# LayerNorm by ScalarE's Sqrt, bias products beside the first evacuation, and a few orders changed, in a graph layer kernel

## The chip, the cores and the metric

One Trainium2 chip, all 8 cores, each with 4 of the 32 graphs; no core talks to another. The time is the device time of the slowest core, in microseconds (us), a median over executions.

## The reference, cut to what matters

For x of shape (32, 256, 128) and a 0/1 adjacency adj of (32, 256, 256), all in float32:

```
h  = max((x - mean) / sqrt(var + 1e-5), 0)                # over the 128 features
c  = relu(bn1(conv1d(h, 1 tap)));  c = bn2(conv1d(c, 17 taps))
x_conv = relu(c + h)
s  = h @ w_se.T + b_se;  A = exp(-|s_n - s_m|^2) * adj
msg = relu(h @ w_msg.T + b_msg);  x_nmp = A @ msg
gi = [x_conv, x_nmp] @ w_ih.T + b_ih;  gh = h @ w_hh.T + b_hh
r, z = sigmoid(gi_r + gh_r), sigmoid(gi_z + gh_z);  n = tanh(gi_n + r * gh_n)
out = x + (1 - z) * n + z * h
```

## The kernel before, in words

A core holds 1024 tokens: 8 tiles of 128 tokens, in two halves of four. Every engine has its instructions written out by hand in one order; semaphores alone tie the engines together, so the order in the code is the order on each queue.

**The norm.** x comes in four groups of two tiles (`xt`), groups 0 and 2 issued by SyncE (SP, L187), 1 and 3 by ScalarE (ACT, L231), behind which ACT issues the row of message biases (`brow`, two equal rows, L233). VectorE (DVE) takes statistics of each tile (`norm_stats`, L355), aggregates them per half (`norm_moments`, L361), adds epsilon (`var_eps`, L365) and negates the mean (L366). GpSimd (POOL) raises var_eps to the power -1/2 (`rstd`, L216). Of the first half DVE applies the norm to tiles 0 and 1 (`norm_apply`, L369), ACT to tiles 2 and 3 in two steps (`centre`, L236, and `scaled`, L240); of the second half DVE takes three tiles and ACT one. DVE takes the statistics and moments of both halves ahead of its first application.

**TensorE (PE) until the wide convolution.** It starts with products of a tile of ones with itself (`warm`, L602), whose result nobody reads: 13, then 1 behind the statistics, 1 behind var_eps and 2 behind rstd. Each f32 product of the code shows as two records. Then: the transposes of half 0 (L611), two products that put the message bias into both lots of messages (`message_bias`, L619, which need `brow_parts`: the row rounded, its rounding error, by L442, L444 and L447 on DVE), the first convolution of half 0 (L616, which needs h from ACT's evacuation, L244), the transposes of half 1, two lots of messages (L626), the first convolution of half 1, the points of the affinity (L635), two more lots of messages.

**The wide convolution** of 17 taps is done on four interleaved phases of the nodes, with sums of taps and differences of phases. Its first products (`plain_group`, L597, f32) need the first difference (`dif0`, L474, from conv1's evacuation, L248) and tap sums (`tap_sum`, L385, from the filters `w2_raw`, one DMA of 1.1 MB, L189). The later ones (L592) are split: each operand is rounded to fp32r (`_hi`, mostly ACT) and the rest is taken as a second operand (`_lo`, mostly DVE), three products for each term.

**Then** distances (L653), their Exp on ACT (`affinity`, L253), the mask on DVE (L389), the aggregation, and the gates of the GRU: HID (from h), CON (from the convolution) and AGG (from the aggregate) parts of reset (two halves), candidate and update, tanh on ACT, and the rest on DVE up to four output DMAs (L196).

One table load of ACT serves the whole kernel.

Of the kernel before, what the change touches and what calls it, by code (L numbers as in the profile page):

```python
# [4 lines left out]
P = 128  # L5
# [27 lines left out]
WARM_UP, WARM_STATS, WARM_VAR, WARM_RSTD = 13, 1, 1, 2  # L33
# [15 lines left out]
def gnn_layer(nc, x_tok, x_chan, mask_t, first, bias_rows, w2, wg, out):  # L49
# [3 lines left out]
    with ctx:  # L53
# [3 lines left out]
        def sem(name):  # L57
# [6 lines left out]
        brow, brow_hi, brow_low_row = sb("brow", [P, P]), sb("brow_hi", [P, P], f32r), sb("brow_low_row", [P, P])  # L64
        brow_parts, ones_r = sb("brow_parts", [P, P], f32r), sb("ones_r", [P, P], f32r)
# [7 lines left out]
        minus_half = sb("minus_half", [P, TILES])  # L73
# [6 lines left out]
        var_eps, rstd = sb("var_eps", [P, TILES, 1]), sb("rstd", [P, TILES, 1])  # L80
# [32 lines left out]
        pool_chain, ident_set, half_set, ones_set, ones_r_set, pad_set = (  # L113
            sem(n) for n in ("pool_chain", "ident_set", "half_set", "ones_set", "ones_r_set", "pad_set"))
# [3 lines left out]
        st_done, mom_done, var_done, mean_done, rstd_done, xn_done, ctr_done, xa_done = (  # L118
            sem(n) for n in ("st_done", "mom_done", "var_done", "mean_done", "rstd_done", "xn_done", "ctr_done", "xa_done"))
# [21 lines left out]
        rh_done, brow_zero, brow_hi_done, brow_low_done, bias_set, e_done, nk_done, y_done = (  # L141
            sem(n) for n in ("rh_done", "brow_zero", "brow_hi_done", "brow_low_done", "bias_set", "e_done", "nk_done",
# [58 lines left out]
        def _(pool):  # L201
# [9 lines left out]
            minus_half1 = minus_half[:].unsqueeze(2)  # L211
            pool.wait_ge(half_set, 1)
            for k in range(2):
                at = half_tiles(k)
                pool.wait_ge(var_done, k + 1)
                pool.tensor_tensor(rstd[:, at], var_eps[:, at], minus_half1[:, at], ALU.pow).then_inc(rstd_done, 1)  # L216
            pool.wait_ge(affine_chain, 1)
            pool.tensor_tensor(scale_c[:], tmp_c[:], minus_half[:, 0:2], ALU.pow).then_inc(scale_pow, 1)
# [9 lines left out]
        def _(act):  # L228
            for g in (1, 3):
                at = slice(g * GROUP, (g + 1) * GROUP)  # L230
                act.dma_start(xt[:, at], x_tok[g]).then_inc(s_x[g], 16)  # L231
            act.wait_ge(brow_zero, 1)
            act.dma_start(brow[0:2], bias_rows).then_inc(s_row, 16)  # L233
# [53 lines left out]
            act.wait_ge(mean_done, 1)  # L287
            centre(2)
            centre(3)
            act.wait_ge(rstd_done, 1)  # L290
            scaled(2, 1)
            scaled(3, 2)
            act.wait_ge(mean_done, 2)
            centre(7)
            h_evac(0)
            act.wait_ge(rstd_done, 2)
            scaled(7, 3)
            h_evac(1)
# [37 lines left out]
            act.activation(wg_hi[:, CON:AGG + 1], wg_raw[:, CON:AGG + 1], ACT.Copy).then_inc(wg_hi_done, 1)  # L336
            for b in range(CORE_B):
                affinity(b)
# [12 lines left out]
        def _(dve):  # L351
# [6 lines left out]
            def norm_moments(k):  # L358
# [62 lines left out]
            dve.memset(brow[:], 0.0).then_inc(brow_zero, 1)  # L421
# [8 lines left out]
            dve.tensor_copy(ones_r[:], ones[:]).then_inc(ones_r_set, 1)  # L430
# [132 lines left out]
            for b in range(CORE_B):  # L563
                affinity(b)
# [20 lines left out]
        def _(pe):  # L585
# [103 lines left out]
            for q in range(2):  # L689
                messages(q, 0)  # L690
# [124 lines left out]
```

## Time and profile before

| what | us |
|---|---|
| median of 3 runs | 53.29 (53.02 to 53.31) |
| the profiled execution's own time | 52.83 |
| its span: core 4, the slowest, and all cores | 50.9, 50.5 to 50.9 |
| busy on core 4: PE, DVE, ACT, POOL | 45.7, 40.5, 25.1, 4.7 |

How to read it: the span goes from the first to the last instruction of a core; the device time also has what lies around it. A matmul's end is modelled, and weight loads run beside matmuls. The rows below give start, duration and, in brackets, the idle time of the engine ahead of an instruction and what ended it. Line numbers are those of the kernel before.

### The profile page before, as it was taken

The page shows a single profiled execution, that of the slowest core. Times are in us where ns is not written, and L with a number is a line of the kernel's source. Part 1 is how long each engine was busy: PE and PEld are TensorE (multiplying, and loading weights), DVE is VectorE, ACT ScalarE, POOL GpSimd, SP SyncE. Part 2 cuts the span into 40 slices and gives each one's busy share as a digit, 9 for nine tenths or more (in the row PEclk, how much of TensorE's full clock was granted, in tenths as well). Part 3 has the DMA queues.
Part 4 walks back from the last instruction along what each step waited for, and adds up shares of the span by engine and source line. Part 5 has one row for each costly group of instructions (what it writes and reads, how often), then busy time and mean ns, then how long its engine had stood idle before and what let it go on. Part 6 is the DMA issues. An engine that isn't in the chain of part 4 may idle for free.

```text
span 50.7 us, 802 instructions; the slowest of 8 cores (50.5 to 50.9 us)
## 1 busy us (share of the span) xinstructions
PE 45.2 (89%) x282; PEld 39.0 (77%) x282; DVE 40.7 (80%) x100; ACT 25.2 (50%) x45; POOL 4.7 (9%) x14
## 2 busy tenths in 40 slices
PE   1999997999799999999999999999999999999000
PEld 1999854764688888899987999988888878998000
DVE  3239999968999999999999899999592494899810
ACT  0270667186999981899102930435405505753300
POOL 4400787400000000000000000000000000000000
PEclk9999999999999999999999999999999999999999
DMA  0499799941389870000000000000000000001441
GB/s 0 119 289 154 194 310 310 281 169 62 71 316 310 268 278 16 0 0 0 0 0 0 0 0 0 13 0 0 0 0 0 0 0 0 0 0 65 141 151 56
DMA packets 1879, 4.53 MB, mean 89 GB/s; under 512 B 210, under 2 KB 1364, under 8 KB 1620
## 3 DMA queue, kind: packets, MB, share of 16 engines
q1 hardware_dynamic: 1584, 4.23, 27.8%
q10 hardware_dynamic: 292, 0.26, 1.8%
q8 instruction: 2, 0.03, 0.3%
q14 instruction: 1, 0.01, 0.1%
HBM read 3.97 MB, written 0.52 MB: 88 GB/s over the span
## 4 chain that ended last, share of the span: by engine, by line
PE 66%; DMA 19%; DVE 4%; SPq 2%; issue 2%; ACT 1%; DVEq 0%
PE bank L592 44%; PE bank L597 19%; DMA w_raw<-w 19%; PE bank L653 2%; SPq L187 2%; DVE w_sum L385 1%; DVE dif L474 1%; ACT tz L284 1%; DVE cand L412 1%; DVE final L418 1%; SPq L188 1%; DVEq L417 0%
## 5 line engine op out<-in xcount | busy, mean ns | idle before, releaser
L602 PE MATMUL bank<-ones 128*128 128x128 f32 x34 | 5.8, 341 | 1.1 <-DVE ones L420 1.0
L602 PEld LDWEIGHTS bank<-ones 128*128 128x128 f32 x34 | 5.4, 251 | 1.2 <-DVE ones L420 1.0
L597 PE MATMUL bank<-dif,w_sum 128*128 128x256 f32 x16 | 3.9, 384 | 0.3 <-DVE dif L474 0.3
L592 PE MATMUL bank<-xa_hi,wa_hi 128*128 128x256 f32 x14 | 4.0, 285 | 0.0
L592 PE MATMUL bank<-xa_lo,wa_hi 128*128 128x256 f32 x14 | 4.0, 285 | 0.0
L592 PE MATMUL bank<-xa_hi,wa_lo 128*128 128x256 f32 x14 | 4.0, 284 | 0.0
L253 ACT ACTIVATE bank<-bank 128x512 f32<-128x512 f32 x4 | 2.1, 590 | 3.4 <-PE bank L653 3.4
L597 PE MATMUL bank<-mask,msg 128*128 128x256 f32 x16 | 3.6, 379 | 0.0
L597 PEld LDWEIGHTS bank<-dif,w_sum 128*128 128x128 f32 x16 | 2.9, 188 | 0.8 <-issue 0.4
L592 PE MATMUL bank<-xb_hi,wb_hi 128*128 128x256 f32 x12 | 3.5, 294 | 0.0
L592 PE MATMUL bank<-xb_hi,wb_lo 128*128 128x256 f32 x12 | 3.4, 286 | 0.0
L592 PE MATMUL bank<-xb_lo,wb_hi 128*128 128x256 f32 x12 | 3.4, 286 | 0.0
L597 PEld LDWEIGHTS bank<-mask,msg 128*128 128x128 f32 x16 | 3.0, 190 | 0.4
L385 DVE TENSOR_TENSOR w_sum<-w_raw 128x512 f32<-128x512 f32 x4 | 2.7, 685 | 0.6 <-DMA w_raw<-w 0.6
L355 DVE BATCH_NORM_STATS2 stats<-xt 128x6 f32<-128x128 f32 x8 | 1.8, 282 | 1.6 <-DMA xt<-x_tok 1.6
L592 PE MATMUL bank<-h_hi,wg_hi 128*128 128x512 f32 (+1 forms) x8 | 3.1, 386 | 0.0
L257 ACT ACTIVATE xc_hi<-xc 128x512 fp32r<-128x512 f32 x2 | 1.3, 632 | 3.5 <-DVE xc L535 3.5
L274 ACT ACTIVATE tr<-bank,bias_c 128x512 f32<-128x512 f32 x2 | 1.4, 692 | 2.9 <-PE bank L592 2.9
L395 DVE SCALAR_TENSOR_TENSOR tr<-tr,ghn 128x512 f32<-128x512 f32 x2 | 1.4, 692 | 1.7 <-ACT tr L274 1.7
L592 PE MATMUL bank<-h_lo,wg_hi 128*128 128x512 f32 (+1 forms) x8 | 2.7, 340 | 0.0
L592 PE MATMUL bank<-xc_hi,wg_lo 128*128 128x512 f32 (+1 forms) x8 | 2.7, 340 | 0.0
L592 PE MATMUL bank<-h_hi,wg_lo 128*128 128x512 f32 (+1 forms) x8 | 2.7, 339 | 0.0
(127 smaller groups left out, 126.2 us busy)
## 6 DMA issues: line engine op xcount, KB each, us to landing
w_raw<-w SPq DMA_DIRECT2D x1, 1088.0 KB, 9.5
mask<-mask_t SPq DMA_DIRECT2D x1, 1024.0 KB, 7.1
wg_raw<-wg SPq DMA_DIRECT2D x1, 576.0 KB, 10.4
res<-x_chan SPq DMA_DIRECT2D x1, 512.0 KB, 8.4
out<-final SPq DMA_DIRECT2D x4, 128.0 KB, 1.9
xt<-x_tok ACTq DMA_DIRECT2D x2, 128.0 KB, 3.5
xt<-x_tok SPq DMA_DIRECT2D x2, 128.0 KB, 2.9
first_sb<-first SPq DMA_DIRECT2D x1, 160.0 KB, 5.9
```

Source lines behind the costliest of these rows:

```text
L187: sp.dma_start(xt[:, at], x_tok[g]).then_inc(s_x[g], 16)
L188: sp.dma_start(first_sb[:], first).then_inc(s_first, 16)
L253: act.activation(bank[B_DIST[b]][:], bank[B_DIST[b]][:], ACT.Exp).then_inc(exp_done, 1)
L257: act.activation(xc_hi[:, halves(2 - c)], xc[:, halves(2 - c)], ACT.Relu).then_inc(xch_done, 1)
L274: act.activation(tr[:, halves(1 - c)], bank[B_R[c]][:], ACT.Tanh, bias=bias_c[:, 2:3], scale=0.5)\
L355: last = dve.bn_stats(stats[:, t], xt[:, t])
L385: dve.tensor_tensor(w2_sum[:, k], w2_raw[:, a:a + 13:4], w2_raw[:, b:b + 13:4], ALU.add).then_inc(done, 1)
L395: dve.scalar_tensor_tensor(tr[:, at], tr[:, at], 1.0, ghn[:, at], ALU.add, ALU.mult).then_inc(rg_done, 1)
L592: last = pe.matmul(out_, w, x, start=first and q == 0, stop=last_ and q == len(pairs) - 1)
L597: last = pe.matmul(out_, w, x, start=q == 0, stop=q == len(terms) - 1)
L602: pe.matmul(bank[B_WARM][:, 0:P], ones[:], ones[:], start=True, stop=True)
L653: last = pe.matmul(bank[B_DIST[b]][:, m * N_NODE:(m + 1) * N_NODE], factor[at, 0, m * P:(m + 1) * P], factor[at, 1], start=True, stop=True)
```

## The change

- **Norm.** ACT computes `std = Sqrt(var + eps)` of a half as soon as its moments are there (`deviation`), with epsilon as a bias tile; DVE takes the reciprocal (`norm_scale`). POOL's power and `var_eps` go. In both halves DVE applies three tiles and ACT one. DVE's order: statistics 0 and 1, moments 0, statistics 2, scale 0, applications 0 to 2, the bias row, statistics 3, moments 1, and so on.
- **Tables.** A Sqrt of one column ahead of the rest, and an Exp of one column ahead of the affinities, so that each set of tables is loaded there.
- **Bias row.** Its DMA is issued second on ACT's queue and has 32 rows (two of bias, 30 of zeros); ACT rounds it (`brow_hi`) ahead of the first Sqrt; one DVE instruction makes minus the parts, and the products take minus ones.
- **TensorE.** Warm-up 10, 1 and 1 products in place of 13, 1, 1 and 2; the first lot of messages ahead of the second half's transposes; the gates' reset parts in the order HID 0, HID 1, CON 0, CON 1, AGG 0, AGG 1.
- **DVE.** `dif0` ahead of the tap sums; the rounding of h's second half later; the second base sum behind the affinities.

The diff without the declarations of buffers and semaphores:

```diff
@@ -30,7 +30,7 @@
 EPS = 1e-5
-WARM_UP, WARM_STATS, WARM_VAR, WARM_RSTD = 13, 1, 1, 2
+WARM_UP, WARM_STATS, WARM_MOMENTS = 10, 1, 1
 BANK = 512
...
@@ -208,14 +209,9 @@
-            minus_half1 = minus_half[:].unsqueeze(2)
             pool.wait_ge(half_set, 1)
-            for k in range(2):
-                at = half_tiles(k)
-                pool.wait_ge(var_done, k + 1)
-                pool.tensor_tensor(rstd[:, at], var_eps[:, at], minus_half1[:, at], ALU.pow).then_inc(rstd_done, 1)
             pool.wait_ge(affine_chain, 1)
-            pool.tensor_tensor(scale_c[:], tmp_c[:], minus_half[:, 0:2], ALU.pow).then_inc(scale_pow, 1)
+            pool.tensor_tensor(scale_c[:], tmp_c[:], minus_half[:], ALU.pow).then_inc(scale_pow, 1)
@@ -226,11 +222,18 @@
         def _(act):
-            for g in (1, 3):
+            def fetch_x(g):
                 at = slice(g * GROUP, (g + 1) * GROUP)
                 act.dma_start(xt[:, at], x_tok[g]).then_inc(s_x[g], 16)
-            act.wait_ge(brow_zero, 1)
-            act.dma_start(brow[0:2], bias_rows).then_inc(s_row, 16)
+
+            fetch_x(1)
+            act.dma_start(brow[0:FEAT], bias_rows).then_inc(s_row, 16)
+            fetch_x(3)
+
+            def deviation(k):
+                act.wait_ge(mom_done, k + 1)
+                act.activation(std[:, half_tiles(k)], moments[:, half_tiles(k), 1:2], ACT.Sqrt, bias=eps[:])\
+                    .then_inc(std_done, 1)
@@ -284,18 +287,19 @@
-            act.wait_ge(mean_done, 1)
-            centre(2)
-            centre(3)
-            act.wait_ge(rstd_done, 1)
-            scaled(2, 1)
-            scaled(3, 2)
-            act.wait_ge(mean_done, 2)
-            centre(7)
-            h_evac(0)
-            act.wait_ge(rstd_done, 2)
-            scaled(7, 3)
-            h_evac(1)
+
+            act.wait_ge(eps_set, 1)
+            act.activation(set_of_sqrt[:], eps[:], ACT.Sqrt)
+            act.wait_ge(s_row, 16)
+            act.wait_ge(brow_zero, 1)
+            act.activation(brow_hi[:], brow[:], ACT.Copy).then_inc(brow_hi_done, 1)
+            for k in range(2):
+                deviation(k)
+                act.wait_ge(mean_done, k + 1)
+                centre(HALF_TILES * k + 3)
+                act.wait_ge(rstd_done, k + 1)
+                scaled(HALF_TILES * k + 3, k + 1)
+                h_evac(k)
             act.wait_ge(affine_chain, 6)
@@ -334,6 +338,7 @@
             act.activation(wg_hi[:, CON:AGG + 1], wg_raw[:, CON:AGG + 1], ACT.Copy).then_inc(wg_hi_done, 1)
+            act.activation(set_of_exp[:], eps[:], ACT.Exp)
             for b in range(CORE_B):
@@ -362,8 +367,12 @@
                 at = half_tiles(k)
-                dve.tensor_scalar(var_eps[:, at], moments[:, at, 1:2], EPS, None, ALU.add).then_inc(var_done, 1)
                 dve.tensor_scalar(minus_mean[:, at], moments[:, at, 0:1], -1.0, None, ALU.mult).then_inc(mean_done, 1)
+
+            def norm_scale(k):
+                dve.wait_ge(std_done, k + 1)
+                dve.reciprocal(rstd[:, half_tiles(k)], std[:, half_tiles(k)]).then_inc(rstd_done, 1)
+                dve.wait_ge(rstd_done, k + 1)
@@ -418,7 +427,9 @@
             dve.memset(ones[:], 1.0).then_inc(ones_set, 1)
-            dve.memset(brow[:], 0.0).then_inc(brow_zero, 1)
+            dve.memset(eps[:], EPS).then_inc(eps_set, 1)
+            dve.memset(brow[FEAT:2 * FEAT], 0.0)
+            dve.memset(brow[2 * FEAT:P], 0.0).then_inc(brow_zero, 1)
             dve.memset(c1[:, :, :, 0:PAD], 0.0)
@@ -427,29 +438,25 @@
             dve.wait_ge(ones_set, 1)
-            dve.tensor_copy(ones_r[:], ones[:]).then_inc(ones_r_set, 1)
+            dve.tensor_scalar(minus_ones[:], ones[:], -1.0, None, ALU.mult).then_inc(minus_ones_set, 1)
             norm_stats(2)
+            norm_scale(0)
+            for t in (0, 1, 2):
+                norm_apply(t)
+            dve.wait_ge(brow_hi_done, 1)
+            dve.scalar_tensor_tensor(minus_brow[:], brow_hi[:].bitcast(f32), ident[:, 1:2], brow[:], ALU.mult, ALU.subtract)\
+                .then_inc(brow_set, 1)
             norm_stats(3)
             norm_moments(1)
-            dve.wait_ge(rstd_done, 1)
-            norm_apply(0)
-            norm_apply(1)
-            dve.wait_ge(s_row, 16)
-            dve.tensor_copy(brow_hi[:], brow[:]).then_inc(brow_hi_done, 1)
-            dve.wait_ge(brow_hi_done, 1)
-            dve.tensor_scalar(brow_low_row[:], brow_hi[:].bitcast(f32), ident[:, 1:2], None, ALU.mult)\
-                .then_inc(brow_low_done, 1)
-            dve.wait_ge(brow_low_done, 1)
-            dve.tensor_tensor(brow_parts[:], brow[:], brow_low_row[:], ALU.subtract).then_inc(bias_set, 1)
             dve.wait_ge(s_first, 16)
                 .then_inc(affine_chain, 1)
-            dve.wait_ge(rstd_done, 2)
+            norm_scale(1)
             for t in (4, 5, 6):
@@ -464,14 +471,13 @@
             h_lo_part(0)
-            h_hi_part(1)
+            dve.wait_ge(pad_set, 1)
+            dve.wait_ge(c1_act, 1)
+            dve.tensor_tensor(dif0[:], shifted(c1[:, 0], UC), twice(c1[:, 1, :, 0:UC]), ALU.subtract).then_inc(d0_done, 1)
             tap_sum(S23, 2, 3, s23_done)
-            dve.wait_ge(pad_set, 1)
-            dve.wait_ge(c1_act, 1)
-            dve.tensor_tensor(dif0[:], shifted(c1[:, 0], UC), twice(c1[:, 1, :, 0:UC]), ALU.subtract).then_inc(d0_done, 1)
             dve.wait_ge(s01_done, 1)
@@ -481,6 +487,7 @@
                 .then_inc(pab_done, 1)
+            h_hi_part(1)
             h_lo_part(1)
@@ -558,10 +565,10 @@
             base_sum(1)
-            base_sum(2)
             dve.wait_ge(s_mask, 16)
                 affinity(b)
+            base_sum(2)
             for c in (1, 2):
@@ -601,13 +608,13 @@
-            def transpose_x(k, by_act):
+            def transpose_x(k):
                 for q in range(HALF_TILES):
                     t = HALF_TILES * k + q
-                    if q < HALF_TILES - by_act:
-                        pe.wait_ge(xn_done, (0, 2)[k] + q + 1)
+                    if q < HALF_TILES - 1:
+                        pe.wait_ge(xn_done, (HALF_TILES - 1) * k + q + 1)
                     else:
-                        pe.wait_ge(xa_done, (0, 2)[k] + q - (HALF_TILES - by_act) + 1)
+                        pe.wait_ge(xa_done, k + 1)
                     last = pe.transpose(bank[B_TRANS[k]][:, q * P:(q + 1) * P], xt[:, t], ident[:])
@@ -616,7 +623,7 @@
             def message_bias(q):
-                pe.matmul(message_lot(q), ones_r[:], brow_parts[:].unsqueeze(1).to_broadcast([P, HALF_TILES, P]),
+                pe.matmul(message_lot(q), minus_ones[:], minus_brow[:].unsqueeze(1).to_broadcast([P, HALF_TILES, P]),
                           start=True, stop=False)
@@ -673,21 +680,19 @@
             warm(WARM_STATS)
-            pe.wait_ge(var_done, 1)
-            warm(WARM_VAR)
-            pe.wait_ge(rstd_done, 1)
-            warm(WARM_RSTD)
+            pe.wait_ge(mom_done, 1)
+            warm(WARM_MOMENTS)
             pe.wait_ge(ident_set, 1)
-            transpose_x(0, 2)
-            pe.wait_ge(ones_r_set, 1)
-            pe.wait_ge(bias_set, 1)
+            transpose_x(0)
+            pe.wait_ge(minus_ones_set, 1)
+            pe.wait_ge(brow_set, 1)
             for q in range(2):
             conv1(0)
-            transpose_x(1, 1)
-            for q in range(2):
-                messages(q, 0)
+            messages(0, 0)
+            transpose_x(1)
+            messages(1, 0)
             conv1(1)
@@ -746,16 +751,15 @@
-            reset_part(0, HID, hid, first=True)
+            for c in range(2):
+                reset_part(c, HID, hid, first=True)
             pe.wait_ge(wg_lo_done, 2)
-            pe.wait_ge(xcl_done, 1)
-            reset_part(0, CON, con)
-            reset_part(1, HID, hid, first=True)
+            for c in range(2):
+                pe.wait_ge(xcl_done, c + 1)
+                reset_part(c, CON, con)
             pe.wait_ge(agl_done, 2)
-            reset_part(0, AGG, agg, last_=True).then_inc(r_mm, 1)
-            pe.wait_ge(xcl_done, 2)
-            reset_part(1, CON, con)
-            reset_part(1, AGG, agg, last_=True).then_inc(r_mm, 1)
+            for c in range(2):
+                reset_part(c, AGG, agg, last_=True).then_inc(r_mm, 1)
             for c in range(2):
@@ -797,7 +801,7 @@
                                  np.zeros((P, FIRST_PAD), np.float32)], axis=1),
-        "bias_rows": np.broadcast_to(a["b_msg"], (2, P)),
+        "bias_rows": np.concatenate([np.stack([a["b_msg"]] * 2), np.zeros((FEAT - 2, P), np.float32)]),
         "w2": a["conv2_w"].transpose(1, 2, 0),
```

## Rows read from the trace of the kernel before

**Rows 1.** Spans and granted TensorE clock by core.

```profile
core 4: 50.9 us, clock 1.000
core 5: 50.8 us, clock 1.000
```

**Rows 2.** Chain that ended last on core 4: start us, us, what.

```profile
1.04 6.83 PE bank L602 x34
...
8.34 0.61 ACT h L244
...
9.08 1.10 PE bank L616 x2
...
14.09 6.08 PE bank L597 x28
```

**Rows 3.** The same chain on core 5.

```profile
0.72 3.27 DMA xt<-x_tok
...
14.01 6.08 PE bank L597 x28
```

**Rows 4.** Timeline of core 4: start us, us, engine, line, what.

```profile
2.22 1.28 ACT L236 ACT_TABLE_LOAD   x1 [2.22 <-issue]
...
3.38 0.88 DVE L355 BATCH_NORM_STATS2 stats<-xt 128x6 f32<-128x128 f32 x4 [1.57 <-DMA xt<-x_tok]
...
4.78 0.16 DVE L366 TENSOR_SCALAR minus_mean<-moments 128x4 f32<-128x4 f32 x1
...
4.98 0.69 ACT L236 ACTIVATE xt<-xt,minus_mean 128x128 f32<-128x128 f32 x2 [1.48 <-DVE minus_mean L366]
5.03 1.03 POOL L216 TENSOR_TENSOR rstd<-var_eps,minus_half 128x4 f32<-128x4 f32 x1 [2.90 <-DVE var_eps L365]
...
10.45 1.06 PE L626 MATMUL bank<-first_sb,h 128*128 128x128 f32 x8
10.65 0.60 ACT L244 ACTIVATE h<-bank 128x512 f32<-128x512 f32 x1 [1.43 <-PE bank L611]
...
11.34 1.08 PE L616 MATMUL bank<-h,first_sb 128*128 128x512 f32 x2
...
13.92 1.91 PE L597 MATMUL bank<-dif,w_sum 128*128 128x256 f32 x8
```

**Rows 5.** Timeline of core 5.

```profile
4.92 0.38 DVE L361 BATCH_NORM_AGGREGATE moments<-stats 128x2 f32<-128x6 f32 x4
...
5.54 0.87 DVE L355 BATCH_NORM_STATS2 stats<-xt 128x6 f32<-128x128 f32 x4
...
8.45 0.85 DVE L369 TENSOR_SCALAR xt<-xt,moments,rstd 128x128 f32<-128x128 f32 x3
...
8.54 0.70 PE L619 MATMUL bank<-brow_parts,ones_r 128*128 128x512 f32 x2 [0.33 <-DVE brow_parts L447]
```

**Rows 6.** Warm-up's weight loads by half microsecond: busy (number), clock, DMA; core 1, core 4.

```profile
4.00:4.50 0.50, 0.50 (x7) 1.00 1.09 126
...
6.50:7.00 0.50, 0.50 (x4) 1.00 0.83 279
7.00:7.50 0.50, 0.50 (x7) 1.00 0.98 313
```

**Rows 7.** Chain that ended last on core 7: the filters' transfer.

```profile
2.10 9.50 DMA w_raw<-w
```

**Rows 8.** Timeline of core 4 behind the first plain products.

```profile
18.62 1.34 DVE L382 TENSOR_TENSOR wa_lo<-w_raw,wa_hi 128x1152 fp32r<-128x1152 f32 x1
...
21.42 0.28 PE L592 MATMUL bank<-xa_hi,wa_hi 128*128 128x256 f32 x1
...
27.79 2.05 ACT L253 ACTIVATE bank<-bank 128x512 f32<-128x512 f32 x4 [3.36 <-PE bank L653]
...
36.50 0.69 DVE L546 TENSOR_TENSOR agg_lo<-bank,agg_hi 128x512 fp32r<-128x512 f32 x1 [0.53 <-ACT agg_hi L270]
...
37.77 0.40 PE L592 MATMUL bank<-agg_hi,wg_hi 128*128 128x512 f32 x1
```

More of the change, by code:

```diff
@@ L62, in gnn_layer @@
         wse_sb, vcol = first_sb[:, 2 * P:2 * P + FEAT], first_sb[:, 2 * P + FEAT:FIRST]
-        brow, brow_hi, brow_low_row = sb("brow", [P, P]), sb("brow_hi", [P, P], f32r), sb("brow_low_row", [P, P])
-        brow_parts, ones_r = sb("brow_parts", [P, P], f32r), sb("ones_r", [P, P], f32r)
+        brow, brow_hi = sb("brow", [P, P]), sb("brow_hi", [P, P], f32r)
+        minus_brow, minus_ones = sb("minus_brow", [P, P], f32r), sb("minus_ones", [P, P], f32r)
         p_own, p_sum = sb("p_own", [P, QB]), sb("p_sum", [P, 2 * QB])
@@ L72, in gnn_layer @@
         ident, ones = sb("ident", [P, P]), sb("ones", [P, P])
-        minus_half = sb("minus_half", [P, TILES])
+        minus_half = sb("minus_half", [P, 2])
         scale_c, bias_c, tmp_c = sb("scale_c", [P, 2]), sb("bias_c", [P, 6]), sb("tmp_c", [P, 2])
@@ L79, in gnn_layer @@
         stats, moments = sb("stats", [P, TILES, 6]), sb("moments", [P, TILES, 2])
-        var_eps, rstd = sb("var_eps", [P, TILES, 1]), sb("rstd", [P, TILES, 1])
+        std, rstd, eps = sb("std", [P, TILES, 1]), sb("rstd", [P, TILES, 1]), sb("eps", [P, 1])
+        set_of_sqrt, set_of_exp = sb("set_of_sqrt", [P, 1]), sb("set_of_exp", [P, 1])
         minus_mean = sb("minus_mean", [P, TILES, 1])
@@ L111, in gnn_layer @@
             sem(n) for n in ("s_first", "s_row", "s_w2", "s_wg", "s_mask", "s_res"))
-        pool_chain, ident_set, half_set, ones_set, ones_r_set, pad_set = (
-            sem(n) for n in ("pool_chain", "ident_set", "half_set", "ones_set", "ones_r_set", "pad_set"))
+        pool_chain, ident_set, half_set, ones_set, eps_set, pad_set = (
+            sem(n) for n in ("pool_chain", "ident_set", "half_set", "ones_set", "eps_set", "pad_set"))
         rows_done, minus_rows_done, twice_rows_done, base_f_done = (
@@ L117, in gnn_layer @@
         affine_chain, scale_pow = sem("affine_chain"), sem("scale_pow")
-        st_done, mom_done, var_done, mean_done, rstd_done, xn_done, ctr_done, xa_done = (
-            sem(n) for n in ("st_done", "mom_done", "var_done", "mean_done", "rstd_done", "xn_done", "ctr_done", "xa_done"))
+        st_done, mom_done, std_done, mean_done, rstd_done, xn_done, ctr_done, xa_done = (
+            sem(n) for n in ("st_done", "mom_done", "std_done", "mean_done", "rstd_done", "xn_done", "ctr_done", "xa_done"))
         tr_done, h_done, hh_done, hl_done, c1_mm, c1_act = (
@@ L140, in gnn_layer @@
                              "cand_done"))
-        rh_done, brow_zero, brow_hi_done, brow_low_done, bias_set, e_done, nk_done, y_done = (
-            sem(n) for n in ("rh_done", "brow_zero", "brow_hi_done", "brow_low_done", "bias_set", "e_done", "nk_done",
+        rh_done, brow_zero, brow_hi_done, brow_set, minus_ones_set, e_done, nk_done, y_done = (
+            sem(n) for n in ("rh_done", "brow_zero", "brow_hi_done", "brow_set", "minus_ones_set", "e_done", "nk_done",
                              "y_done"))
```

## The prediction

> **What bounds the kernel now.** I read the cores first, then the chain of waits of two of them, then the timeline of the first 14 us, then the places later on where another engine could hold TensorE (PE). All spans lie within 0.4 us and the slowest is core 4 at 50.9 us [rows 1]. The profiled execution took 52.83 us, so 1.93 us lie around that span; it is 0.46 us under the median of the three plain runs, 53.29 us (its lowest is 53.02). My sum is made against 52.83 and its difference is then taken off the median.
>
> The chain of core 4 is TensorE from 1.04 us on with one hand-over: 17 warm-up products (34 records, two for each f32 product) until 7.87, the transposes, ScalarE's (ACT) evacuation of h, the first 1x1 convolution at 9.08, and from the first plain product of the wide convolution at 14.09 TensorE runs without a pause to its last product [rows 2]. What the change can give is therefore how much earlier that product (L597) starts on the slowest core; all behind it is TensorE's own work. Its span less that start is 50.9 - 14.09 = 36.8 us, and 50.8 - 14.01 = 36.8 us on core 5 [rows 1 to 3].
>
> The cores get there by two roads. Core 4 has its x early and waits for its own warm-up. Core 5 has x late (landed at 3.99; on core 4 the first statistic began at 3.38 [rows 3, 4]): its chain goes through the DMA, the VectorE (DVE) statistics, the applied norm and the bias row's three instructions, to the bias products at 8.54 [rows 3, 5]. I follow both. In the timeline L597 begins at 13.92 on core 4, 0.17 us ahead of the chain's figure [rows 2, 4], and by the same 0.17 at 13.84 on core 5.
>
> **The norm of the first half.** Taken away: the addition of epsilon, and GpSimd's power, 1.03 us of which ACT's scaling and DVE's applying wait for [rows 4]. Added: a Sqrt of 128x4 on ACT and a reciprocal of 128x4 on DVE. No row shows either. The nearest for the reciprocal is the 128x4 negation, 0.16 us, which I take. For the Sqrt: not under that 0.16, not over 0.35, the mean of two 128x128 centrings on ACT (0.69 together); I take 0.3, near the ACT row, since most of a small instruction is fixed [rows 4]. The reciprocal stands behind two statistics of group 2 on DVE, where before it all four statistics and a second aggregation stood between. DVE now applies three tiles, ACT one.
>
> Core 5: aggregation ends at 4.92 + 0.38 = 5.30; Sqrt 5.34 to 5.64; meanwhile DVE does group 2, which began at 5.54, half of 0.87 and a little, to 6.0 [rows 5]. So DVE ends last there, not ACT. Reciprocal to 6.1, three applications (0.85 us) to 7.0 [rows 5]. The last transposes follow about 0.5 us later, 7.5; evacuation 0.60 and the 0.14 us between it and the convolution (8.34 + 0.61, then 9.08 on core 4) give the first convolution at 8.23 [rows 2, 4].
> Core 4: the aggregation ends 0.63 us earlier and group 2 doesn't wait, so reciprocal at 5.2, applications to 6.2, convolution at 7.46. If its TensorE is still slow (below) the transposes take some 0.4 us more: 7.9.
>
> **Bias products.** The DMA now brings 32 rows, ACT rounds them ahead of the norm, and DVE's three instructions on the row become one, which I take at 0.3 us, as one of three applications in 0.85. The two products, 0.70 us from 8.54 on core 5, now lie in the 0.6 us in which ACT evacuates; that is their cover. On core 5 they were the bound [rows 5], so this part is needed for the other to be worth anything. If the cover is gone, 0.5 to 0.7 us come back.
> The row is issued second on ACT's queue and pushes x's group 3 back by one issue. Group 3 is now needed only behind the third application, after 6.2: hidden. But the wait for the row stands ahead of the Sqrt on ACT, and its landing is not shown: it must be there by about 4.3 on core 4 or 4.9 on core 5. Lower bound nothing; upper bound, landing as late as group 2 on core 5 (5.5), 0.8 us on ACT, of which some 0.4 reaches DVE on core 5. I take nothing, the row being 16 KB.
>
> **From the first convolution to L597.** On core 4 this took 13.92 - 9.08 = 4.84 us of TensorE work. It stays, but only one lot of messages, not two, now stands between the second transposes and the second convolution. From the start of that lot (10.45) the evacuation ended 0.80 us later (10.65 + 0.60) and the product began 0.09 to 0.14 later still [rows 4]; one lot covers 0.45, half of 11.34 - 10.45. So a new stall of about 0.47: 5.31 us. L597 at 8.23 + 5.31 = 13.54 on core 5, at 12.8 to 13.2 on core 4. Gain: core 4 0.7 to 1.1, core 5 0.3. The slowest core was 4 and is now 5: 13.92 - 13.54 = 0.38. Group 3's later issue leaves groups 0 to 2 more of the DMA, so I round up: **0.45 us**, 52.83 to 52.4, and 53.29 to **52.85**.
>
> **What costs nothing, and its cover.** First difference ahead of the tap sums: L597 needs it and the first tap sum. It can start at about 10.9 and the two end 1.3 us later, 12.2, ahead of 12.8. This makes the change robust to a late filter transfer: landing at 11.6 on core 7 [rows 7], plus one sum of 0.64, is 12.3. The rounding of h's second half moves behind, so DVE's chain is 0.4 us longer until its last small weights; they ended at 19.96, needed at 21.42 [rows 8]. DVE starts that stretch some 0.7 earlier on core 4, TensorE 1.15: slack falls from 1.4 to about 0.5. The second table load (1.28 us, as the first) and one tiny Exp lie in ACT's 3.36 us of idle time ahead of the first Exp [rows 8]. The second base sum behind the affinities changes nothing DVE ends. Gate order: the second aggregate's low part ended at 37.19, its first user started at 37.77 [rows 8]; with both halves' earlier sources ahead it gets 0.7 us more, and the first tanh comes 0.7 later inside an idle time of DVE. Nothing at the tail.
>
> **A rule against this.** The ACT row shows a load of 1.28 us, 2.22 to 3.50, and no ACT work until 4.98, held by the mean, not by the load [rows 4]. The Trainium skill ("ScalarE: Activation LUTs", section "What ACT_TABLE_LOAD costs") gives 1.28 us plus a drain of 1.38 us for each switch of set; the trace agrees on the first number and doesn't show the second. By that rule the Sqrt of an early core would begin about 0.6 us later and that of core 5 hardly.
>
> **Rivals.**
> (a) Warm-up was the real bound: the slowest core of a plain run is one like core 4. Then 0.9 us: 52.4. For: cores 3 and 4 are at the top. Against: core 5 is 0.1 behind them.
> (b) A transfer takes over: the filters (or group 2) land a microsecond later than here. L597 is then landing + 0.84: with 12.5, 13.3 to 13.4, no gain on that core; 53.15. For: 9.50 us of transfer on core 7 [rows 7].
> (c) ACT is late with the Sqrt, because of the row or because the first work after a table load waits: early cores lose 0.6 of their 0.9, core 5 some 0.1 to 0.4: the edit doesn't do what it says. 53.1.
> (d) Slower: the clock. TensorE starts at the low level (1.2 GHz) and rises to 2.4 on its own time while it is busy: four weight loads in half a microsecond become seven at 4.0 on core 1 but only after 7.0 on core 4 [rows 6]; granted clock 1.00 throughout. Before, 34 records kept it busy until 7.87; now 24, ending at about 6.15, with gaps around the transposes. If the rise comes before 9.6 us, core 4 breaks even at worst (first convolution 7.95, 1.7 us instead of 0.93, L597 at 14.0). If it comes at 11, the messages, transposes and second convolution double too: some 1.3 us more, 54.4. Against it: on the late cores the warm-up, the transposes and the bias products still follow nearly without a gap.
>
> **Chances.** Forecast 0.50; (a) 0.14; (b) 0.10; (c) 0.14; (d) 0.12. 0.5% of 53.29 is 0.27 us, about what a measurement can tell here. Faster by more: nearly all of (a), most of the forecast (its 0.45 has 0.2 of unknown either way) and a little of (b) and (c): 0.61. Within: 0.25. Slower: (d) and a remnant: 0.14. The range reaches from (a) with a little more, 52.2, to just over the old time, 53.6, leaving most of (d) out.
>
> **What would show it.** Right: the first Sqrt at moments + 0.04 us, three applications ended near 6.2 on early and 7.0 on late cores, bias products beside ACT's evacuation, a wait of 0.4 to 0.5 us ahead of the second convolution, L597 at 13.5 on the slowest core, and 36.8 us behind it as before. Wrong: a slow matmul spacing after 8 us, ACT waiting for the bias row, or a new wait of TensorE behind L597.

## The result, and the profile after

The kernel after takes 56.22 us in the median of its runs (55.59 to 56.28), the kernel before 53.30 us beside it: 1.0557 times as long, 95% interval 1.0464 to 1.065. It is slower by 2.9 us, where the prediction had it 0.45 us faster. Here and below the ratios leave out executions in which cores end late out of turn, and the medians do not, so that a ratio is not always the quotient of two medians.

The spans by core, as [rows 1]:

```profile
core 0: 50.7 us, clock 0.984
...
core 4: 51.9 us, clock 0.991
core 5: 52.4 us, clock 0.988
core 6: 53.8 us, clock 0.965
core 7: 53.4 us, clock 0.968
```

They are no longer within 0.4 us of each other but spread over 3 us. The chain of waits of the slowest, core 6, as [rows 2, 3]:

```profile
1.15 0.46 ACTq L230
...
1.64 7.74 DMA xt<-x_tok
...
9.40 0.50 DVE stats L360 x2
...
10.34 0.30 ACT std L235
...
11.28 0.96 PE bank L618 x4
...
12.27 0.61 ACT h L247
...
12.92 2.07 PE bank L623 x2
14.99 1.01 PE bank L642 x8
16.00 1.09 PE bank L633 x8
17.09 6.08 PE bank L604 x28
...
51.04 0.42 DVE final L427
```

It no longer begins with the warm-up or with the first x, but with **x's group 3**: issued at 1.64, behind the row on ScalarE's (ACT) queue, and 7.74 us under way. The group of the first plain products (L604, L597 before) starts at 17.09, and 53.8 - 17.09 = 36.7 us lie behind it, as the 36.8 before [rows 2]. So all of the loss is ahead of L604, as the gain was to be. Over the cores, L604's group starts at 13.71 to 17.09.

The timeline of core 6, as [rows 4, 5]:

```profile
8.10 1.12 PE L623 MATMUL bank<-h,first_sb 128*128 128x512 f32 x2 [0.84 <-DMA first_sb<-first]
...
9.06 0.61 PE L633 MATMUL bank<-first_sb,h 128*128 128x128 f32 x4
...
9.40 0.49 DVE L360 BATCH_NORM_STATS2 stats<-xt 128x6 f32<-128x128 f32 x2 [2.99 <-DMA xt<-x_tok]
...
11.28 0.95 PE L618 MATMUL bank<-ident,xt 128*128 128x128 f32 x4 [1.61 <-DVE xt L378]
```

VectorE (DVE) waits 2.99 us for group 3, TensorE (PE) therefore 1.61 us for the second transposes. Then comes a second loss, in the windows of the same core (length; busy time and count of PE, weight loads, DVE, ACT and GpSimd; granted clock, DMA share, GB/s):

```profile
11.00:12.00 1.00, 0.72 (x4) 0.49 (x5) 1.00 (x8) 0.40 (x1) 1.00 (x3) 1.00 0.32 129
12.00:13.00 1.00, 0.79 (x7) 0.57 (x5) 0.93 (x5) 0.73 (x2) 0.23 (x1) 0.76 0.05 18
13.00:14.00 1.00, 1.00 (x2) 0.41 (x2) 0.70 (x2) 0.53 (x1) 0.00 (x0) 0.50 0.58 131
14.00:15.00 1.00, 1.00 (x6) 0.08 (x8) 1.00 (x3) 0.00 (x0) 0.00 (x0) 0.50 0.84 311
```

The granted clock falls to 0.50, the 1.2 GHz level, behind the wait, and the second product of the first convolution takes 2.07 us, where the first took 1.12. On core 7 it falls too, after one wait of 1.33 us; the product takes 1.83 us there. On the other six it doesn't, not even on core 5, whose wait was 1.70 us: the length of the wait alone does not decide it. From the second product of the convolution to L604's group it is 2.78 us on core 5, 4.17 on core 6 and 4.35 on core 7, so the fall costs such a core 1.4 to 1.6 us. In each of the kernel's six executions two to four cores have a mean granted clock under 0.97; in 56 executions of the kernel before, beside which the experiments ran, no core is under 0.977.

What the change was for did happen. The timeline of core 0, where group 3 was least late:

```profile
2.11 1.28 ACT L292 ACT_TABLE_LOAD   x1 [2.11 <-issue]
...
3.41 0.20 ACT L292 ACTIVATE set_of_sqrt<-eps 128x1 f32<-128x1 f32 x1
...
4.05 0.31 ACT L295 ACTIVATE brow_hi<-brow 128x128 fp32r<-128x128 f32 x1 [0.45 <-DMA brow<-bias_rows]
4.63 0.38 DVE L366 BATCH_NORM_AGGREGATE moments<-stats 128x2 f32<-128x6 f32 x4
...
5.04 0.30 ACT L235 ACTIVATE std<-moments,eps 128x4 f32<-128x4 f32 x1 [0.68 <-DVE moments L366]
...
5.52 0.17 DVE L374 RECIPROCAL rstd<-std 128x4 f32<-128x4 f32 x1
5.72 0.86 DVE L378 TENSOR_SCALAR xt<-xt,moments,rstd 128x128 f32<-128x128 f32 x3
...
6.98 0.70 PE L626 MATMUL bank<-minus_brow,minus_ones 128*128 128x512 f32 x2
7.11 0.60 ACT L247 ACTIVATE h<-bank 128x512 f32<-128x512 f32 x1 [0.96 <-PE bank L618]
```

The Sqrt starts 0.03 us behind the moments and takes 0.30 us, the reciprocal 0.17; the row is rounded 0.68 us before the Sqrt can start; the bias products lie beside the evacuation. Core 5 is the exception: its row landed at 4.98 us, its moments were there at 4.56, and its Sqrt began at 5.22. The first convolution starts at 7.48 to 8.12 on all cores. Then VectorE waits for group 3 on every core, 0.58 us on core 0 and up to 2.99.

### The profile page after: what moved, and what is told of

It reads as the page before. It is cut to its first block, busy times and chain, and to the rows that moved or that the text cites. A ratio compares the mean times of both kernels' runs of the same rounds, so it can differ in the third digit from the quotient of the medians.

```text
span 53.8 us, 786 instructions; the slowest of 8 cores (50.7 to 53.8 us)
## 1 busy us (share of the span) xinstructions
PE 46.2 (86%) x272; PEld 38.8 (72%) x272; DVE 40.9 (76%) x101; ACT 27.3 (51%) x49; POOL 2.6 (5%) x12
## 2 busy tenths in 40 slices
DMA packets 1924, 4.56 MB, mean 85 GB/s; under 512 B 224, under 2 KB 1408, under 8 KB 1664
## 4 chain that ended last, share of the span: by engine, by line
PE 71%; DMA 14%; DVE 4%; ACT 3%; ACTq 2%; issue 1%; DVEq 0%
PE bank L599 41%; PE bank L604 18%; DMA xt<-x_tok 14%; PE bank L623 4%; PE bank L633 2%; PE bank L660 2%; PE bank L642 2%; PE bank L618 2%; ACT h L247 1%; DVE stats L360 1%; ACT tz L287 1%; ACTq L230 1%; DVE cand L421 1%; DVE final L427 1%; ACTq L227 1%
## 5 line engine op out<-in xcount | busy, mean ns | idle before, releaser
L609 PE MATMUL bank<-ones 128*128 128x128 f32 x24 | 5.2, 409 | 1.0 <-DVE ones L429 1.0
L623 PE MATMUL bank<-h,first_sb 128*128 128x512 f32 x4 | 3.2, 892 | 1.1 <-DMA first_sb<-first 0.8
L604 PE MATMUL bank<-dif,w_sum 128*128 128x256 f32 x16 | 3.8, 379 | 0.0
L604 PE MATMUL bank<-mask,msg 128*128 128x256 f32 x16 | 3.6, 379 | 0.0
L604 PEld LDWEIGHTS bank<-mask,msg 128*128 128x128 f32 x16 | 3.0, 190 | 0.4
L604 PEld LDWEIGHTS bank<-dif,w_sum 128*128 128x128 f32 x16 | 2.9, 189 | 0.4
L398 DVE TENSOR_TENSOR mask<-bank,mask 128x512 f32<-128x512 f32 x4 | 2.5, 684 | 1.0 <-ACT bank L256 1.0
L633 PEld LDWEIGHTS bank<-first_sb,h 128*128 128x128 f32 x16 | 2.1, 191 | 1.3 <-issue 1.3
L618 PE MATMUL bank<-ident,xt 128*128 128x128 f32 x8 | 1.6, 296 | 1.6 <-DVE xt L378 1.6
```

What stands on the lines that cost most here:

```text
L398: dve.tensor_tensor(mask[:, b], bank[B_DIST[b]][:], mask[:, b], ALU.mult).then_inc(aff_done, 1)
L604: last = pe.matmul(out_, w, x, start=q == 0, stop=q == len(terms) - 1)
L609: pe.matmul(bank[B_WARM][:, 0:P], ones[:], ones[:], start=True, stop=True)
L618: last = pe.transpose(bank[B_TRANS[k]][:, q * P:(q + 1) * P], xt[:, t], ident[:])
L623: pe.matmul(bank[B_CONV1[k]][:], w1_sb, h[:, halves(k)], start=True, stop=True).then_inc(c1_mm, 1)
L633: last = pe.matmul(o[:, i], h[:, j * HALF + b * P:j * HALF + (b + 1) * P], wm_sb, start=False, stop=i == HALF_TILES - 1)
```

## The experiments

Twelve kernels, each compared with the kernel before on the same chip, not all on one chip. **Theory L** at the outset: group 3 is late because of its place, third on ACT's queue, where the change put it. Of its rivals, C puts the loss down to the clock whatever x does, and R to the row's own transfer, which could also hold the Sqrt. "Lands after" is counted from a transfer's issue.

**1. Groups first, row third.** ACT's queue in the order of before, all else as after.

```
             fetch_x(1)
-            act.dma_start(brow[0:FEAT], bias_rows).then_inc(s_row, 16)
             fetch_x(3)
+            act.dma_start(brow[0:FEAT], bias_rows).then_inc(s_row, 16)
```

> The changed kernel with only ACT's issue order put back: x group 3 ahead of the bias row (still 32 rows). Theory L (late group 3: issued behind the row, its packets meet those of the filters): group 3 lands near 5 us instead of 7.4 to 9.4, TensorE reaches the first plain product of the wide convolution at 12.8 to 13.6 on all cores, 52.6 to 53.0 us. Theory C (the clock: 12 warm-up products are too few and TensorE falls to 1.2 GHz whatever x does): some cores still at the low level behind 12 us, 55 us or more. Theory R (the 32-row transfer itself is in the way): group 3 lands at 5, but the row lands late and holds the Sqrt, 53.5 or more.

Measured: 56.16 us, 1.0437 [1.0354, 1.0519]; the ratio rests on two executions, of 55.04 and 55.69 us. Group 3 lands in time (at most 4.1 us after issue; after: 5.8 to 7.8). But now the row, third, takes 3.9 to 4.9 us instead of 2.6 to 3.8, and ACT waits for it ahead of the Sqrt. Timeline of core 0:

```profile
6.27 0.31 ACT L295 ACTIVATE brow_hi<-brow 128x128 fp32r<-128x128 f32 x1 [2.66 <-DMA brow<-bias_rows]
6.49 0.28 ACT L235 ACTIVATE std<-moments,eps 128x4 f32<-128x4 f32 x1
```

The Sqrt comes 1.45 us later than in the kernel after, and with it the first half; four cores run the first convolution's product at the low clock (1.72 to 2.05 us for 1.10). So putting the queue back alone does not help: the new place of the row's wait needs an early row.

**2. The row as small as before** (two partitions, 1 KB instead of 16), second on the queue.

```
-            act.dma_start(brow[0:FEAT], bias_rows).then_inc(s_row, 16)
+            act.wait_ge(brow_zero, 1)
+            act.dma_start(brow[0:2], bias_rows).then_inc(s_row, 16)
```

> The changed kernel with its issue order, but the row's transfer of 2 partitions as before (4 packets' worth instead of 64). Theory L: no difference to the changed kernel, group 3 lands at 7 to 9, 55.8 to 56.5 us. Theory R (number of the row's packets): group 3 lands by 5.5 and the time is 53.

56.12 us, 1.0563 [1.0511, 1.0616]; group 3 lands after 5.3 to 8.3 us. The row's size is not it.

**3. The kernel before with the row ahead of group 3**, the part of the change that the prediction had called hidden.

```
-            for g in (1, 3):
+            fetch_x(1)
+            act.dma_start(brow[0:2], bias_rows).then_inc(s_row, 16)
+            fetch_x(3)
```

(the wait for the zeroed row stays ahead of its transfer)

> The kernel before with one change: the bias row's issue ahead of x group 3's on ACT. Theory L: group 3 lands 2 to 4 us later, and since the statistics of all groups stand ahead of the first application here, both halves wait: first convolution 2 to 4 us later, 55.5 to 57.5 us. Theory C: 17 warm-up products are kept, so 53.3, no change.

58.57 us (58.03 to 59.73) against 53.03: at least 5.0 us slower by this alone, more than the whole change costs. The kernel before has the statistics of group 3 ahead of the first half's applications, so everything waits; and in the profiled execution cores 0, 1, 5 and 6 ran at a granted clock of 0.969 to 0.970. Chain of core 6, then its timeline in the next fence:

```profile
1.73 7.87 DMA xt<-x_tok
...
19.35 6.08 PE bank L600 x28
```

```profile
9.62 0.49 DVE L358 BATCH_NORM_STATS2 stats<-xt 128x6 f32<-128x128 f32 x2 [4.00 <-DMA xt<-x_tok]
```

**4. Group 3 on SyncE's queue**, behind group 2 and ahead of the first weights; the row stays second on ACT's. It is issued at about the same moment as in the kernel after.

```
-            for g in (0, 2):
+            for g in (0, 2, 3):
...
-            fetch_x(3)
```

> The changed kernel with x group 3 issued by SP behind group 2 (at about 1.6 us, the same moment as in the changed kernel) and ahead of the first weights and the filters; the row stays second on ACT. If the moment of issue makes group 3 late: 7 us or later again, 56. If it is late because it shares the DMA engines with the filters' long packets, issued half a microsecond later on the other queue: in one queue it is served ahead of them, lands by 5.5, and the time is that of the kernel with the order put back, 52.6 to 53.2, the filters half a microsecond later.

53.30 us, 1.0039 [0.9992, 1.0087]. Nearly all of the loss is gone. Group 3 lands after 3.3 to 5.0 us, no core falls to the low clock, L604's group starts at 12.96 to 13.80, where the prediction had 13.54 on the slowest. DVE's last pass starts at 46.91 to 47.76, against 47.70 to 48.16 before. But the spans are not shorter, 50.1 to 51.7: the last outputs land late. Its outputs on core 2, by the tile's view:

```profile
DMA to landing us min/median/max: 2.0/2.7/3.6
```

In the kernels before and after the slowest output takes 2.0 to 2.3 us, here 2.6 to 3.6. The DMA view shows what is different. Of the same core, from 45 to 51 us:

```profile
q14 instruction: 1, 0.01, 2.1%
```

One packet of 8 KB, of the kind in which instructions come, started at 47.4 us, in the middle of the outputs, and took 2.00 us. In the kernel before no such packet falls into that stretch; its last ones start at 52.2 to 52.6 us, behind the last output.

**5. The row on SyncE's queue**, third of five there, and groups 1 and 3 on ACT's.

```
+            sp.dma_start(brow[0:FEAT], bias_rows).then_inc(s_row, 16)
...
-            act.dma_start(brow[0:FEAT], bias_rows).then_inc(s_row, 16)
```

> The changed kernel with both x groups 1 and 3 issued first on ACT and the 32-row bias row moved to SP, behind group 2 and ahead of the first weights. Theory L (only what is issued last on ACT's queue, beside the filters on SP's, is late): group 3 lands by 5.5, the row by 5, L604 starts at 12.8 to 13.5, and with the usual 2.3 us behind the last DVE instruction the time is 52.4 to 52.9. If the outputs take a microsecond longer whenever the compute part ends early (as it looked in the run with group 3 on SP), 53.2 again.

54.38 us, 1.0150 [1.0077, 1.0223]. The row takes 3.2 to 5.3 us and still holds the Sqrt; group 3, second on ACT's queue, takes 3.1 to 5.6; cores 3 and 4 see the low clock; the outputs are late again (up to 3.5).

**6. The kernel before with group 3 on SyncE's queue.**

```
-            for g in (0, 2):
+            for g in (0, 2, 3):
...
-            for g in (1, 3):
+            for g in (1,):
```

> The kernel before with x group 3 on SP. The run with group 3 on SP ended its compute 0.6 to 1.2 us earlier than the kernel before, and yet its spans were not shorter: the last output landed 3.5 us behind the last DVE instruction instead of 2.3. If the longer queue of SP (one DMA and 144 packets more) makes the outputs slow: spans of 51.5 to 52 and 54 us here. If the outputs are slow because of something in the changed kernel: 53.0, and 2.3 us behind the last DVE instruction.

53.51 us, 1.0068 [1.0035, 1.01]. The slowest output takes 1.9 to 2.5 us: one more transfer on SyncE's queue does not by itself make the outputs as late as in experiment 4.

**7. Six products where TensorE waits for group 3**, all else as after: the price of the clock.

```
             messages(0, 0)
+            warm(6)
             transpose_x(1)
```

> The changed kernel (group 3 late) with six warm-up products more between the first lot of messages and the second half's transposes, 1.3 us at the high clock. Theory: of the 2.9 us lost, 1.3 on the slowest cores is TensorE at 1.2 GHz behind its wait. With the filling no core falls, all L604 starts lie about 36.8 us ahead of the ends, and the slowest core comes to 52.5: 55.0 us. If the fall has nothing to do with the idle stretch, 56.2 as before.

55.11 us, 1.0344 [1.0282, 1.0405]. Group 3 is as late as ever (4.8 to 8.2 us), but in the profiled execution no core falls, and in one of the other three a single core does (0.969). Timeline of core 4:

```profile
9.88 0.49 DVE L360 BATCH_NORM_STATS2 stats<-xt 128x6 f32<-128x128 f32 x2 [2.98 <-DMA xt<-x_tok]
...
13.40 1.12 PE L623 MATMUL bank<-h,first_sb 128*128 128x512 f32 x2 [0.24 <-ACT h L247]
```

1.12 us for the product, against 2.07 on core 6 of the kernel after with the same wait of 2.99. Of the 2.9 us lost, 56.22 - 55.11 = 1.1 are thus the clock's fall and 1.8 the wait itself; the two ratios say the same, with some 0.6 us of uncertainty.

**8. Experiment 5 with the second transposes ahead of the first messages**, TensorE's order of before.

```
             conv1(0)
-            messages(0, 0)
             transpose_x(1)
+            messages(0, 0)
             messages(1, 0)
```

> As the kernel with the row on SP, and TensorE's order of before: transposes of the second half, then both lots of messages. My stall: one lot covers 0.45 of 0.94 us of evacuation, so the new order costs 0.45 us where the second half is ready in time; without it 0.2 to 0.45 us less than with it (DVE's last application at 8.7 against the end of the convolution at 8.4 gives some of it back): 52.2 to 52.6. If the stall is nothing: equal.

54.06 us, 1.0129 [1.0087, 1.0171]: within the interval of experiment 5. The second convolution follows the first after 2.46 us instead of 2.66, so TensorE gains 0.2 us, too little to show beside outputs as late as these (slowest 2.9 to 3.6 us, over the cores).

**9. The row used late.** ACT's queue as in experiment 1, and the row's work moved behind the point where it lands: its rounding behind the second half's centring on ACT, its combining behind the second applications on DVE (not in the cut below), the bias products behind the second transposes, beside the second evacuation, and with them the first lot of messages, as in the kernel before. SyncE's queue untouched.

```
             for k in range(2):
                 deviation(k)
...
                 centre(HALF_TILES * k + 3)
+                if k == 1:
+                    act.wait_ge(s_row, 16)
+                    act.wait_ge(brow_zero, 1)
+                    act.activation(brow_hi[:], brow[:], ACT.Copy).then_inc(brow_hi_done, 1)
...
             conv1(0)
-            messages(0, 0)
             transpose_x(1)
+            for q in range(2):
+                message_bias(q)
+            messages(0, 0)
             messages(1, 0)
```

> The kernel after, with ScalarE's queue in the order group 1, group 3, row, and the row's rounding moved behind the second half's centring on ScalarE, the combining pass behind the second half's applications on VectorE, both bias products and both message lots behind the second transposes on TensorE. SyncE's queue stays as it was. Theory L (only the place on the queue costs: whoever is third there lands 4 to 8 us late, and nobody waits for the row before 8 us now): group 3's statistics start at 6.4 to 7.0 without a wait, no core falls to the low clock, L604's group starts at 13.1 to 13.9, the last pass of VectorE at 47.0 to 47.8; with outputs that land as in the kernel before (2.1 us at most) the time is 52.3 to 52.8. Theory O (outputs land slowly whenever the computation ends earlier, whatever stands on SyncE's queue): they take 2.8 to 3.6 us at most and the time is 53.0 to 53.5. Rival Q (group 3 or the row is late whatever the order): over 54.

Ratio 0.9843 [0.9781, 0.9905]: faster than before by 1.6%. Three of its six executions are in that ratio, 52.16 to 52.65 us; in the other three, 53.92 to 54.47 us, one or two cores ended about 2 us behind the rest at a granted clock of 0.967 or 0.968, and over all six the median is 53.28 us, no better than before. The row now takes 4.2 to 6.2 us to land and nobody waits for it. Timeline of core 4:

```profile
6.40 0.48 DVE L361 BATCH_NORM_STATS2 stats<-xt 128x6 f32<-128x128 f32 x2
...
7.76 1.10 PE L624 MATMUL bank<-h,first_sb 128*128 128x512 f32 x2 [0.78 <-ACT h L247]
...
7.99 0.29 ACT L300 ACTIVATE brow_hi<-brow 128x128 fp32r<-128x128 f32 x1
...
9.31 0.70 PE L627 MATMUL bank<-minus_brow,minus_ones 128*128 128x512 f32 x2
9.44 0.60 ACT L247 ACTIVATE h<-bank 128x512 f32<-128x512 f32 x1 [0.85 <-PE bank L619]
```

No wait stands ahead of group 3's statistics or of the row's rounding on this core. L604's group starts at 13.27 to 14.16, and the slowest output takes 1.9 to 2.5 us. Theory O, that outputs are slow whenever the computation ends early, is refuted.

**10. Experiment 4 with the last two outputs issued by ACT.**

```
+            for q in (2, 3):
+                act.wait_ge(y_done, q + 1)
+                act.dma_start(out[:, PIECES[q]], final[:, PIECES[q]]).then_inc(s_out[q], 16)
```

> The kernel with group 3 on SyncE's queue, and the last two of the four output pieces issued by ScalarE behind its last tanh. If the slow landing of its outputs (2.6 to 3.6 us at most) belongs to SyncE's queue, which there holds one more transfer than before, the last pieces land in 2.0 to 2.2 us and the time is 52.5 to 52.9. If it belongs to what all cores write at once, they take as long as there, and the time is 53.1 to 53.5. The two queues could also share the core's transfer engines between pieces and end later together: 53.5 to 54.

53.16 us, 0.9962 [0.9927, 0.9997]; slowest output 2.2 to 3.0 us. Between the two expectations, and hardly clear of experiment 4's interval. The instruction packet is there too, started at 47.8 to 49.0 us; it took 0.53 us on core 0, whose last output took 2.1, and 1.70 us on core 5, whose last took 3.0.

**11. Experiment 9 with TensorE's gap filled.**

```
+            warm(3)
             pe.wait_ge(s_first, 16)
             conv1(0)
```

> The kernel with the row used late, and three more warm-up products between the first transposes and the first product of the first convolution, where it leaves TensorE 0.8 us without work (core 4: transposes end at 6.98, product at 7.76). In some of its executions one or two cores ended about 2 us behind the others at a granted clock of 0.967. Theory F (the clock of such a core fell at or behind that gap): no execution has such a core now, the time is 52.2 to 52.7 in all. Rival S (the disturbed executions come by themselves, as they do now and then in the kernel before): as many as there. The three products take 0.66 us in a gap of 0.78 and cost nothing; if they delay the first convolution, by 0.1 us at most.

52.41 us median over all its runs (52.24 to 53.13), 0.9844 [0.9788, 0.99]. No core with a low clock in six executions (none under 0.981); even with the slowest of them the median is 1.6% under before's 53.24.

**12. The same with gate order and base sum put back.**

```
-            for c in range(2):
-                reset_part(c, HID, hid, first=True)
+            reset_part(0, HID, hid, first=True)
             pe.wait_ge(wg_lo_done, 2)
...
+            base_sum(2)
             dve.wait_ge(s_mask, 16)
...
-            base_sum(2)
```

> As the kernel with the gap filled, and the products of the reset gate as well as the last base sum back in the order of before. The prediction put this part of the change at nothing. Theory N: the ratio of this kernel to before is that of the filled one within 0.3%, 52.2 to 52.7 us. Rival G (the new gate order takes a wait out of the end of the kernel): 0.3 to 0.8 us longer than the filled one, seen as a longer way from L605's group to the last pass of VectorE than 33.96 us.

52.58 us, 0.9841 [0.978, 0.9903], the same. Chain of core 0:

```profile
13.73 6.08 PE bank L605 x28
...
47.67 0.42 DVE final L428
```

33.94 us from one to the other; in experiment 11 33.96 (13.41 to 47.37). So this part of the change is worth nothing; the ratios alone, 0.6% wide to either side, could not say so. But one core in one of its six executions ran 2 us long at 0.964: the filling does not rule that out, and none in six against three in six is too few to say that it helps.

## Why the prediction was wrong

**The step that failed** is the sentence on ACT's queue: "The row is issued second on ACT's queue and pushes x's group 3 back by one issue. Group 3 is now needed only behind the third application, after 6.2: hidden." It priced the move at one issue (0.46 us) and assumed the same time under way. The runs show that the place sets the time under way. The time to land, on the fastest and on the slowest of the eight cores, in the profiled executions:

| kernel | third on ACT's queue | its landing, us | second there, us |
|---|---|---|---|
| after | group 3 | 5.8 to 7.8 | row, 2.6 to 3.8 |
| small row (2) | group 3 | 5.3 to 8.3 | row, not recorded |
| before, row second (3) | group 3 | 5.3 to 7.9 | row, not recorded |
| gap filled (7) | group 3 | 4.8 to 8.2 | row, 2.6 to 3.4 |
| before | row | not recorded | group 3, 3.5 to 4.6 |
| groups first (1) | row | 3.9 to 4.9 | group 3, 3.4 to 4.1 |
| row used late (9) | row | 4.2 to 6.2 | group 3, 3.5 to 4.6 |
| row on SyncE (5) | none | | group 3, 3.1 to 5.6 |
| group 3 on SyncE (4) | none | | row, 2.9 to 3.6 |

In experiment 4 group 3 leaves at the same moment and takes 3.3 to 5.0 us, so it is neither the later issue nor group 3's size. What it meets stands in the packet records of the same traces. Group 3 is 128 packets of 1 KB, 0.05 us each in experiment 1; the filters are 128 packets of 8.5 KB, 0.4 to 0.6 us each on average, the first of them at 4.0 to 5.2 us. In experiment 1 group 3's packets start at 2.9 to 3.3 us and the last ends at 4.0 to 4.6, and by then at most one packet of the filters has started. In the kernel after they start at 3.4 to 3.8 and the last ends at 6.9 to 8.8; by then 33 to 115 of the filters' 128 have started. So a start some 0.4 us later puts group 3 among the filters' long packets. An estimate by bytes agrees in size: 1088 KB over 16 engines are 68 KB each, at the 343 GB/s that core 6 reached some 3.2 us. No run moved the filters themselves, so this is seen beside the delay, not varied. The Trainium skill ("DMA: Bandwidth & Descriptors", section "Queues, rings and completion order") says that each DMA engine alternates between the queues that have work for it, a whole packet at a time. The records agree that both queues are served at once: on core 6, from the first packet of the filters to the last of group 3, 112 packets of group 3 and 96 of the filters started; which engine served which they do not tell.

Had that step stood alone, the kernel would have been some 1.8 us slower than before. **The other 1.1 us is the clock**, which rival (d) had, with the wrong trigger: it feared a late rise after the shorter warm-up. The rise was in time on the cores of the kernel after (their records of the granted clock begin at 4.7 to 7.2 us, with 1.00); the fall came later, behind the wait (experiment 7). Its 1.3 us for the low level was the right size: 1.4 to 1.6 on a core.

The rest, point by point:
- The norm's first half: right. Sqrt 0.30 (taken 0.3), reciprocal 0.17 (0.16); the first convolution at 7.48 to 8.12 against 7.46 and 8.23.
- The row in time: right on most cores of the kernel after (rounding at 3.81 on core 6, 4.05 on core 0), wrong on core 5, where it landed at 4.98 us, the Sqrt came 0.6 us late and DVE waited 0.38 us for it. It held only because the row was second: experiment 1 shows the upper bound exceeded, 1.45 us instead of 0.8.
- Bias products covered: right.
- Convolution to L604, 5.31 us: measured 5.28 with group 3 on time (experiment 10, core 0, 7.83 to 13.11 in the timeline, by which the prediction counts). L604 at 13.54 on the slowest core: 13.63 and 13.57 in experiments 4 and 10. The sum of these parts was right to 0.1 us; it was made for a kernel in which group 3 comes in time.
- "Leaves groups 0 to 2 more of the DMA": true of group 2, which lands after 2.8 to 3.5 us where it took 2.9 to 4.4 before. It did not bring the first statistics forward (3.27 to 3.76 us, core 4 before 3.38), and it is small beside what group 3 lost.
- What was taken at nothing: the gate order, shown (experiment 12). The second table load ran from 24.58 to 25.86 on core 0, ahead of an Exp at 27.41. DVE's small weights ended at 20.66, their first products came at 21.02: slack 0.36 (taken 0.5). The 36.8 us behind L604 stayed.
- Rival (b), a transfer that takes over, was the right kind and had the wrong transfer: it looked at the filters and group 2, because these were late in the trace, and not at the one that the change moved. It stood there with a chance of 0.10 and at 53.15 us.
- Rival (c): on core 5 of the kernel after; experiment 1 shows it at its full price.
- The rule on the table: the first activation behind the load begins at 3.41, the load ends at 2.11 + 1.28 = 3.39. The trace gives 0.02 us to the drain for which the Trainium skill ("ScalarE: Activation LUTs", section "What ACT_TABLE_LOAD costs") has 1.38 us, so the row decides for none here.

**The late outputs.** In experiments 4, 5, 8 and 10 the slowest output lands up to 1.5 us later than in the kernel before. On all 32 cores of these four traces an instruction packet of 8 KB starts while the outputs are under way (47.4 to 51.2 us) and takes 0.5 to 2.0 us; where it took 1.5 us or more, the slowest output took 3.0 us or more. In the other ten traces none starts there: the last one comes at 22.7 to 27.1 us, or behind the last output. This is seen side by side on every core, not varied. So it is neither the early end (experiments 9, 11, 12) nor the issuing queue alone (10).

**Open:** what sets the moment of that packet; these four kernels have one more transfer on SyncE's queue and this change, and experiment 6 has the transfer without the change and its packet behind the outputs. And why single cores fall to the low clock in some executions of experiments 9 and 12, 4 of 12: none in 56 executions of the kernel before did, so it seems to come with these kernels.

## What to carry to other kernels

Price a move on a DMA queue by what will be under way on the other queues when its turn comes, not by the time of one issue: here one place cost 2 to 4 us for 128 KB. What must be early goes to the first two places, and what must stand third is used late; with the row used late, the messages' order put back and TensorE's gap filled (experiment 11) the kernel is 1.6% faster than before, not 5.6% slower. Where a change puts a wait into the warm part of TensorE's work, count the clock's fall with it.

## What the runs showed of the hardware that was not expected

- The third transfer on ACT's queue, beside long transfers of SyncE's, took 4.8 to 8.3 us for 128 KB and 3.9 to 6.2 us for 16 KB; second there, 3.1 to 5.6 and 2.6 to 3.8. In the packet records 128 packets of 1 KB share the stretch with up to 115 of 8.5 KB.
- On core 6, after waits of TensorE of 0.84 and 1.61 us with 1.6 us of work between them, the granted clock fell to 0.50 for some 3 us; in experiment 7's profiled execution, with products in the second wait, no core had a product at that level. A wait of 1.70 us on core 5 passed without a fall.
- The first activation behind a table load started 0.02 us after its end.
- The slowest 128 KB output took 2.0 to 2.1 us in the kernel before and up to 3.6 in others that write the same; there one instruction packet of 8 KB, up to 2.0 us long, fell among the outputs.
